# Expert numbers in PSUM, a later rounding of half the residual, and a new order of the prologue and of each pair

### Which function is being tuned?

```python
# x (64, 32, 512); 64 sequences
h = einsum('bct,bcd->bdt', x, weights[condition])        # mixes the 32 tokens, one of 16 matrices
q, k, v = h @ Wq.T, h @ Wk.T, h @ Wv.T                    # 32 query heads, 8 key heads, 16 wide
a = causal_softmax(rope(q) @ rope(k).T / 4) @ v           # the top-k mask keeps all 32 keys
x = x + a @ Wo.T
# two linear layers, the first with experts
logits = x @ Wr.T + 5 * one_hot(language, 8)
gates = top-2 of 8, softmax over the two, else 0
y = x @ W.T + 2 * einsum('bter,bte,eor->bto', x @ A, gates, B)
x = x + y @ Wf.T + bias + sum_e c_e s_e (y @ Af_e.T) @ Bf_e.T
```

### What does the change do?

A constant of the eight expert numbers is copied once into free columns of the PSUM bank `b_out0`; where a tile's outputs lie in that bank, the comparisons read it there, and `second` is written beside it. The rounding of the residual's upper half (`x1_high`, `x1_low` of half 1) goes from the end of a round to the next round. In rounds 1 to 6 half of the output layers stands between the two query projections, and gating before the third rotation. The prologue and round 0 get another order: the keys and values of pair 1 are projected before round 0, the load of `w2b2` is cut in two, one more of its low parts goes to GpSimd, and two of `wo`'s go to VectorE.

```diff
+NUMBERS = HALF + P
+        numbers = b_out0[:, NUMBERS:NUMBERS + E2]
+        second_beside = b_out0[:, NUMBERS + E2:NUMBERS + 2 * E2]
+        def mix_bank(n, t):
+            return b_o if (n, t) == (0, 1) else b_mix
...
# gpsimd, body(k)
                 else:
                     shift(k, 2)
+                    x1_low(k - 1, 1)
                     normalise(k, 2)
                     rope_sum(n, 0)
                     shift(k, 3)
                     k_low(n)
+                    rope_sum(n, 1)
                     k_blocks_low(n, 0, 0)
-                    rope_sum(n, 1)
                     normalise(k, 3)
...
                 if k == 0:
                     x1_low(k, 0)
-                x1_low(k, 1)
# gpsimd, prologue
+            w2b2_low(0)
+            w2b2_low(1)
             rope_sum(0, 0)
-            w2b2_low(0)
             k_low(0)
+            k_blocks_low(0, 0, 0)
             rope_sum(0, 1)
-            k_blocks_low(0, 0, 0)
...
             normalise(0, 0)
             normalise(0, 1)
-            k_blocks_low(0, 1, 1)
-            for c in range(C):
-                wo_low(c)
+            wo_low(0)
+            wo_low(1)
# scalar
-                act.dma_start(w2b2_raw[:, :, :], w2b2).then_inc(sm["w2_in"], 16)
+                act.dma_start(w2b2_raw[:, 0:2, :], w2b2[:, 0:2, :]).then_inc(sm["w2_in"], 16)
+                act.dma_start(w2b2_raw[:, 2:4, :], w2b2[:, 2:4, :]).then_inc(sm["w2_rest"], 16)
...
                 if k > 0:
                     mix_high(n, 1)
-                if k > 0:
                     o_high(k, 0)
+                    x1_high(p, 1)
...
                 probs_T_copy(k, 2)
-                q_high(n, 2)
-                probs_T_copy(k, 3)
...
+                else:
+                    probs_T_copy(k, 3)
+                    q_high(n, 2)
...
                 x1_high(k, 0)
                 if pair(p) and k < PAIRS - 2:
                     gate_exp(p, 1)
-                x1_high(k, 1)
# vector
+            def place_numbers():
+                dve.wait_ge(sm["fused_l"], C)
+                nc.vector.tensor_copy(numbers, iota).then_inc(sm["biased"], 1)
+                dve.wait_ge(sm["biased"], 4)
...
-                count(nc.vector.tensor_scalar(first[:, :], iota, idxf[:, 0:1], None, ALU.is_equal))
-                count(nc.vector.tensor_scalar(second[:, :], iota, idxf[:, 1:2], None, ALU.is_equal))
+                own_bank = output_banks(p, t) is b_out
+                choices, other = (numbers, second_beside) if own_bank else (iota, second[:, :])
+                count(nc.vector.tensor_scalar(first[:, :], choices, idxf[:, 0:1], None, ALU.is_equal))
+                count(nc.vector.tensor_scalar(other, choices, idxf[:, 1:2], None, ALU.is_equal))
                 step(nc.vector.tensor_scalar(gs[:, 2:3], gs[:, 1:2], 1.0 / SCALING, 1.0 / SCALING, ALU.mult, ALU.add))
                 count(nc.vector.reciprocal(gs[:, 3:4], gs[:, 2:3]))
-                count(nc.vector.scalar_tensor_tensor(out=gates[:, :], in0=second[:, :], scalar=gs[:, 1:2],
+                count(nc.vector.scalar_tensor_tensor(out=gates[:, :], in0=other, scalar=gs[:, 1:2],
                                                      in1=first[:, :], op0=ALU.mult, op1=ALU.add))
...
                 row_sums(k, 3)
                 row_inverses(k, 3)
-                if k > 0:
-                    rope(n, 2)
                 if pair(p):
                     choose_experts(p, 0)
                     weigh_experts(p, 0)
                     gate_hidden(p, 0)
+                if k > 0:
+                    rope(n, 2)
...
# tensor, body(k)
                 if k == 0:
-                    project_kv(n)
+                    project_q(n, 1)
                 elif k > 1:
                     mix(n, 1)
...
                 if k == 0:
-                    project_q(n, 1)
+                    project_q_part(n, 2, 0)
                     scores(k, 3)
-                    project_q(n, 2)
+                    project_q_part(n, 2, 1)
                     fused_product(4)
                 else:
                     project_kv(n)
                     scores(k, 3)
                     project_q(n, 1)
+                    output_layers(p, 0, 0)
                     project_q(n, 2)
-                    output_layers(p, 0, 0)
                     if pair(n + 1):
                         output_layers(p, 0, 1)
# tensor, prologue
             update_product(0)
             mix(0, 0)
             update_product(1)
+            update_product(2)
             mix(0, 1)
-            update_product(2)
+            update_product(3)
             project_kv(0)
             project_q(0, 1)
-            update_product(3)
             project_q(0, 2)
             transpose_v(0)
             mix(1, 0)
             fused_product(0)
             mix(1, 1)
+            fused_product(1)
             scores(0, 0)
-            fused_product(1)
+            fused_product(2)
             scores(0, 1)
-            fused_product(2)
             fused_product(3)
+            project_kv(1)
```

More of the change, by code:

```diff
@@ L175, in program @@
             wo_done x1_sum x1_h x1_l fin gate_steps gate_exp gated ghT ghT_h ghT_l fin2 y_sb
-            xres_in ids_in w_first biased x1_l_last"""
+            xres_in ids_in w_first biased x1_l_last w2_rest wo_l_dve"""
         sm = {n: sem(n) for n in names.split()}
@@ L267, in _ @@
             spread_v(0, 1)
-            sp.wait_ge(sm["w2b2_l"], 1)
-            sp.wait_ge(sm["w2b2_l_dve"], C - 1)
+            sp.wait_ge(sm["w2b2_l"], 2)
+            sp.wait_ge(sm["w2b2_l_dve"], 2)
             sp.dma_start(wo_raw, wo).then_inc(sm["wo_in"], 16)
@@ L362, in body @@
                     k_low(n)
-                    shift(k, 2)
                     k_blocks_low(n, 0, 0)
                     rope_sum(n, 1)
+                    shift(k, 2)
+                    k_blocks_low(n, 0, 1)
+                    shift(k, 3)
                     normalise(k, 2)
-                    shift(k, 3)
                     q_low(n, 1)
@@ L370, in body @@
                     rope_sum(n, 2)
-                    k_blocks_low(n, 0, 1)
                     q_low(n, 2)
@@ L411, in _ @@
             k_blocks_low(0, 1, 0)
+            k_blocks_low(0, 1, 1)
             shift(0, 1)
@@ L421, in _ @@
             q = PAIRS - 1
+            x1_low(q - 1, 1)
             shift(q, 2)
@@ L455, in w2b2_high @@
             def w2b2_high(c):
-                if c == 0:
-                    act.wait_ge(sm["w2_in"], 16)
+                act.wait_ge(sm["w2_in" if c < 2 else "w2_rest"], 16)
                 nc.scalar.copy(w2b2_hi[:, c, :], w2b2_raw[:, c, :]).then_inc(sm["w2b2_h"], 1)
@@ L461, in mix_high @@
                 act.wait_ge(sm["mixed"], 2 * n + t + 1)
-                nc.scalar.copy(hT_hi[:, :, t], b_mix[:, :].rearrange("p (c n) -> p c n", c=C)).then_inc(sm["hT_h"], 1)
+                nc.scalar.copy(hT_hi[:, :, t], mix_bank(n, t)[:, :].rearrange("p (c n) -> p c n", c=C)).then_inc(sm["hT_h"], 1)
             def value_high(n):
@@ L558, in body @@
                     mix_high(n, 1)
-                if k > 0:
                     o_high(k, 0)
+                    x1_high(p, 1)
                 if k == 0:
-                    value_high(n)
+                    k_high(n)
                     o_high(k, 0)
-                    k_high(n)
+                    q_high(n, 1)
                     exps(k, 2)
+                    k_blocks_high(n, 0)
+                    exps(k, 3)
                 else:
@@ L570, in body @@
                     k_high(n)
-                k_blocks_high(n, 0)
                 if k == 0:
-                    q_high(n, 1)
-                    exps(k, 3)
                     k_blocks_high(n, 1)
                 else:
+                    k_blocks_high(n, 0)
                     exps(k, 3)
@@ L584, in body @@
                 probs_T_copy(k, 2)
-                q_high(n, 2)
-                probs_T_copy(k, 3)
+                if k == 0:
+                    probs_T_copy(k, 3)
+                    q_high(n, 2)
+                    mix_high(n + 1, 0)
+                    o_high(k, 1)
+                else:
+                    probs_T_copy(k, 3)
+                    q_high(n, 2)
                 if pair(p):
                     gh_high(p, 0)
-                if pair(n + 1):
-                    mix_high(n + 1, 0)
-                o_high(k, 1)
+                if k > 0:
+                    if pair(n + 1):
+                        mix_high(n + 1, 0)
+                    o_high(k, 1)
                 if k == 0:
@@ L612, in _ @@
             full_high(1)
+            w2b2_high(0)
+            full_high(2)
+            w2b2_high(1)
             value_high(0)
-            full_high(2)
-            w2b2_high(0)
+            full_high(3)
+            w2b2_high(2)
             k_high(0)
-            w2b2_high(1)
-            w2b2_high(2)
             w2b2_high(3)
@@ L621, in _ @@
             q_high(0, 1)
-            full_high(3)
             value_copy(0)
@@ L625, in _ @@
```

(94 more changed lines are left out.)

### Where does the old version spend its time?

The page is one execution under the profiler, slowest core; times in us unless marked ns, Lnnn a source line. Parts: engine busy times, 40 slices in busy tenths (PEclk is TensorE's granted clock), DMA queues, the critical chain, the costliest instruction groups (busy, mean ns, idle before and its releaser), DMA issues.

```text
span 320.6 us, 6366 instructions
## 1 busy us (share of the span) xinstructions
PE 291.3 (91%) x2274; PEld 274.2 (86%) x2274; DVE 225.8 (70%) x487; ACT 131.7 (41%) x287; POOL 182.7 (57%) x175
## 2 busy tenths in 40 slices
PE   7896899789969999799979997999979996999995
PEld 6486789688969999799979997999979995988895
DVE  1699567575776687786887688586878687668453
ACT  1566364534641426324642345224642363233320
POOL 4038688949671839373864569174846567375010
PEclk9999999999997999999999999799999999999999
DMA  7951540023102140213112220104011200202001
GB/s 253 407 188 20 141 141 2 11 23 102 35 18 24 42 153 4 31 35 130 44 22 46 99 71 16 18 35 164 7 26 42 67 34 19 49 2 97 34 35 65
DMA packets 33649, 22.06 MB, mean 69 GB/s; under 512 B 21586, under 2 KB 27858, under 8 KB 33234
## 3 DMA queue, kind: packets, MB, share of 16 engines
q1 hardware_dynamic: 31954, 16.11, 17.9%
q10 hardware_dynamic: 1536, 5.53, 4.3%
q0 software_dynamic: 128, 0.02, 0.0%
HBM read 16.40 MB, written 5.24 MB: 68 GB/s over the span
## 4 chain that ended last, share of the span: by engine, by line
DVE 34%; PE 34%; POOL 16%; ACT 6%; issue 6%; DMA 2%; ACTq 1%; DVEq 0%; POOLq 0%
PE b_qkv L993 10%; PE b_s L993 8%; POOL wqkv_raw L302 6%; DVE rope_sin L690 5%; PE b_po L1094 5%; PE b_out L993 5%; DVE rowmax L702 4%; POOL q_sum L317 4%; DVE second L769 3%; DVE gates L772 3%; DVE wqkv_raw L696 3%; DVE rowsum L706 3%; DVE rope_cos L687 3%; ACT wqkv_raw L506 2%; POOL Kbd_lo L336 2%
## 5 line engine op out<-in xcount | busy, mean ns | idle before, releaser
L302 POOL TENSOR_TENSOR wqkv_raw<-wqkv_raw,rowmax 128x512 f32<-128x512 f32 x32 | 33.7, 1052 | 70.6 <-DVE rowmax L702 70.5
L993 PE MATMUL b_qkv<-hT_hi,wqkv_hi 128*128 128x256 f32 x192 | 54.5, 284 | 0.0
L993 PE MATMUL b_qkv<-hT_hi,wqkv_lo 128*128 128x256 f32 x192 | 53.9, 281 | 0.0
L993 PE MATMUL b_qkv<-hT_lo,wqkv_hi 128*128 128x256 f32 x192 | 53.9, 281 | 0.0
L506 ACT ACTIVATE wqkv_raw<-wqkv_raw 128x512 f32<-128x512 f32 x32 | 20.1, 630 | 69.5 <-POOL wqkv_raw L302 69.5
L307 POOL TENSOR_TENSOR wqkv_raw<-wqkv_raw,rowinv 128x512 f32<-128x512 f32 x32 | 33.7, 1054 | 13.6 <-DVE rowinv L710 13.6
L993 PEld LDWEIGHTS b_qkv<-hT_hi,wqkv_hi 128*128 128x128 f32 x192 | 36.2, 189 | 0.8 <-DVE hT_lo L664 0.5
L993 PEld LDWEIGHTS b_qkv<-hT_lo,wqkv_hi 128*128 128x128 f32 x192 | 36.2, 189 | 0.2 <-issue 0.2
L993 PEld LDWEIGHTS b_qkv<-hT_hi,wqkv_lo 128*128 128x128 f32 x192 | 36.2, 189 | 0.0
L336 POOL TENSOR_TENSOR Kbd_lo<-kT_lo,const 128x512 fp32r<-128x512 f32 x32 | 34.2, 1076 | 0.5
L696 DVE TENSOR_TENSOR wqkv_raw<-b_s,const 128x512 f32<-128x512 f32 x32 | 22.1, 689 | 14.7 <-PE b_s L993 14.2
(11 more groups left out here) (181 smaller groups left out, 795.0 us busy)
## 6 DMA issues: line engine op xcount, KB each, us to landing
xt<-x_dram SPq DMA_DIRECT2D x16, 256.0 KB, 3.6
wfull<-xT_dram SPq DMA_DIRECT2D x8, 512.0 KB, 3.4
out_dram<-afbf_sb SPq DMA_DIRECT2D x16, 256.0 KB, 2.1
wqkv_raw<-wqkv_dram ACTq DMA_DIRECT2D x4, 384.0 KB, 6.5
w2b_raw<-w2b_dram ACTq DMA_DIRECT2D x1, 1280.0 KB, 11.2
afbf_sb<-afbf_dram ACTq DMA_DIRECT2D x1, 1024.0 KB, 5.4
wfull<-wf_dram ACTq DMA_DIRECT2D x1, 1024.0 KB, 7.9
v_scratch<-vst SPq DMA_DIRECT2D x16, 64.0 KB
```

Source lines behind the costliest of these rows:

```text
L302: nc.gpsimd.tensor_tensor(att[:, u % 2], att[:, u % 2], m, ALU.subtract).then_inc(sm["shifted"], 1)
L993: last = nc.tensor.matmul(dst, a, b, start=(first and c == 0 and n == 0), stop=(final and c == len(chunks) - 1 and n == 2))
```

### How fast was the old version?

| | |
|---|---|
| profiled execution, own time | 322.29 us |
| its span, granted TensorE clock | 320.6 us, 0.989 |
| PE / DVE / POOL / ACT busy | 291.3 / 225.8 / 182.7 / 131.7 us |
| 0 to 16.2 us (start): PE busy | 12.50 us |
| 16.2 to 49.8 us (rest of prologue): PE busy | 29.89 of 33.60 us |
| 49.8 to 76.6 us (round 0): PE busy | 23.95 of 26.80 us |
| 148.4 to 183.1 us (a middle round): PE, DVE, POOL, ACT busy | 32.59, 26.65, 21.34, 14.51 of 34.70 us |
| 288.0 to 320.6 us (end): PE busy | 27.88 of 32.60 us |

### What was predicted before the run?

The prediction took TensorE, busy for 32.59 of 34.70 us of a settled pair, as the bound, but for one wait of about 1.9 us. It summed 325.3 - 8.5 - 3 to 313.8 us, range 308.5 to 318.5.

### Faster or slower?

The kernel now needs 3.9% less time.

The changed kernel took 311.34 us (311.23 to 311.48, 4 runs) against 323.96 us before (322.38 to 325.41, 4 runs): a ratio of 0.961, 95% interval 0.955 to 0.967. The profiled execution took 311.25 us with a span of 309.2 us; the span was 320.6 us before.

What follows compares the result with a forecast made beforehand.

Steps and rivals of the forecast that it cites:

- The small products and PSUM: First tile's gating: GpSimd slows two VectorE products over 8 columns in SBUF; a PSUM operand saves 0.8 us each.
- The new order: Middle pairs: earlier output layers, gating before third rotation; gated values come 4 to 5 us earlier, ending TensorE's 1.9 us wait.
- 1.4 us in each of six rounds, 8.5 us: Six middle pairs: part of the ended 1.9 us wait kept, 1.4 us each, 8.5 us in all.
- The prologue and the first pair, 3 us: Kernel start: part of a 2.7 us product-weight wait goes, first pair's key projection comes earlier; 3 us on both.
- The later rounding "costs nothing": Residual half's rounding, moved later, lies in idle time of ScalarE and GpSimd and costs nothing.
- The way to the slower side, 331 us: Six pairs: small products stay slow despite PSUM, third rotation and scores 1 us later; 331 us, slower by over 1%: 0.03.

### Why was the prediction right, and where its steps were not?

The main cause of the measured gain is the end of one wait of TensorE, 1.9 us in a middle round, for VectorE's gated values. It came from tiny VectorE operations over 8 columns with their operands in SBUF, which lasted about 1.0 us instead of 0.2 because each ended only with the GpSimd instruction beside it. Moving the operands to PSUM, and nothing else, took the kernel before from 324.89 to 306.27 us, and its middle rounds from 34.65 to 32.45 us. But the whole change acts on the wait in two ways at once: without the PSUM operands and the new order of output layers and gating it still took 309.69 us, and GpSimd's new order alone, two lines exchanged in the kernel before, gave 310.05 us.

**The small products and PSUM: right.** The prediction said that GpSimd slows them in SBUF, and that a PSUM operand saves 0.8 us each. The comparison and the product that it named went from 1.08 and 1.05 to 0.22 and 0.21 us while GpSimd stayed busy; the first comparison, which it left out, gained another 0.3 us (0.54 to 0.23). The prediction placed both beside one GpSimd instruction of 1.04 us; the product ran beside the next one, of 1.26 us. The Trainium skill, "SBUF — State Buffer", section "Who interferes with whom", says that VectorE and GpSimd share one pair of ports as an exclusive lock, held for a whole instruction, which a VectorE operation needs in a 2-port mode or with two SBUF inputs. The trace agrees: the two slowed operations end 0.03 us after GpSimd's. With the changed kernel's operands put back in SBUF the time was 333.06 us.

**The new order: its credit failed.** The prediction had half of the output layers and the gating issued sooner: "The gated values come 4 to 5 us earlier than now, and the 1.9 us wait ends." Both were so (4.6 us earlier), but PSUM alone ends the wait, and the order only cost. With the old order put back the changed kernel took 308.27 us and a middle round 32.61 instead of 33.44 us. The third rotation, put behind the gating, delays the sum of the queries; ScalarE's rounding of the gated values stands behind that of the queries, and TensorE waits 0.72 us for it. The prediction had named both: the low half of the queries about 1 us later (it was 1.5 us), and some tenths of a wait for the experts' product.

**1.4 us in each of six rounds, 8.5 us: a little too much.** The wait of 1.9 us gave way to 0.7 us; at full clock a middle round gained 1.2 us, and all six 7.4 us.

**The prologue and the first pair, 3 us: mis-sized.** Round 1 began 1.1 us earlier, at 76.6 us. The 2.7 us wait for the product weight became one of 2.3 us for another low part, and TensorE waited 1.2 us longer for normalised scores. Even the 1.1 us are not sure: three other kernels with the new prologue began round 1 at 78.05 to 78.5 us, as the granted clock was 0.66 or 0.67 from 30 to 35 us, behind that wait, and the four with the old prologue began it at 77.3 to 77.9 us, with and without such a fall.

**What the sum left out.** In the profiled kernel before, two rounds ran a stretch at half the clock after the long wait and took 1.5 us more each; after the change none did, which gave 2.95 us. The sum of 11.5 us met the span's 11.4 us by luck, as this made up for the two terms that were too large (7.4, 1.1 and 2.95 us). The time itself, 311.34 us, was 2.5 us below the 313.8 us forecast, in the main because the sum starts from 325.3 us, where the traced execution took 322.29. And nothing was put down for GpSimd's order, whose exchange of two lines gave nearly the time of the whole change, as the comparisons then ran at a gap of 0.15 us between two of its instructions. The gains of PSUM and of GpSimd's order don't add, since both remove the same wait.

**The later rounding "costs nothing": right, but it also gained.** Alone it took the kernel from 322.78 to 320.88 us, 0.37 us in a middle round; a 0.2 us wait for a copy by ScalarE went with it, and the rest of the gain stays open.

**The way to the slower side, 331 us:** its mechanism is real, and its condition (small products that stay slow in the new order) wasn't met. Where it was, the kernel took 333.06 us.

### What carries over to other kernels?

Look for tiny VectorE operations whose duration varies at equal shape, and see whether each ends with a GpSimd instruction; here a PSUM operand freed them wherever GpSimd stood, while a better order on GpSimd did so only as long as they met the gap: without PSUM, one comparison lasted 0.23 us in one round and 1.15 us in the next, at the same place beside GpSimd to within 0.01 us. When a wait can be ended by a shorter operation or by a new order, time each alone: here the order that was to shorten the wait cost 0.83 us a round once the operation was short. Undo each part of a bundle, since parts that remove the same wait don't add, and one that costs time hides among them.

### What did the runs show of the hardware?

One-column operations between the slowed ones stayed at 0.14 to 0.17 us beside the same GpSimd instructions, in every run. The small comparisons, in SBUF and beside GpSimd, took 0.22, 0.54, 1.08 or 1.32 us at one shape, by where they fell in its instruction. With the constant read from PSUM all 71 that ran beside GpSimd, in three kernels, took 0.22 or 0.23 us, also where the result went to SBUF (`first`).

An idle stretch of TensorE of 1.9 to 3.0 us was followed in some rounds by about 3 us at a granted clock of 0.50 and in others not, in the same execution and after the same wait (1.9 us with and without); in three rounds of two other kernels it was nearly 7 us, after waits of 2.7 to 3.0 us. Executions of the kernel before took 321.1 to 325.7 us with mean clocks of 0.989 down to 0.971, and one took 327.9 us at 0.961; the clock is not all of that spread, as two at 0.984 took 322.8 and 325.2 us. The changed kernel, without such a stretch, repeated within 0.25 us. The Trainium skill, "TensorE: Matmul & The Clock Gate", section "What's actually happening", tells of these two levels, 1.2 and 2.4 GHz, set by how busy the engine was; the trace agrees on the levels (0.50 and 1.00).
